# Layer-0 sums moved from VectorE to ScalarE, and two late tower groups kept off VectorE

## The diff under test

Four things. (1) From the fifth pair on, VectorE's reduction over d of layer 0 is left out; ScalarE makes that sum in 32 pieces, 16 ahead of the squares of the next pair and 16 behind them. In the fifth pair, VectorE reduces only what was left of layer 1 of the fourth. (2) For the sixth and the seventh tower group (numbers 5 and 6), VectorE's two instructions are left out. (3) TensorE makes their second hidden layer with units in partitions (8 matmuls of 128x128 in place of 16 of 64 by 256) and their score with 2 matmuls of one column. (4) ScalarE adds bias and relu in two instructions a group and copies the score out.

```diff
@@ -115,6 +115,9 @@
         own_acc = mlp[:, 0:UNITS]
         h1_acc = mlp.rearrange("p (m g) -> p m g", m=MLP1 // P)
         h2_acc = mlp[:, 0:MLP2]
+
+        h2_units = mlp[:, 0:MLP2 // P * GROUP].rearrange("p (m g) -> p m g", m=MLP2 // P)
+        score_acc = mlp[:, MLP2 // P * GROUP:MLP2 // P * GROUP + 1]
         score_last_acc = mlp[0:1, 0:GROUP]
         h1_last = [bank[:, 0:GROUP] for bank in sums]
         h2_last = [acc[n][:, 0:GROUP] for n in range(2)]
...
@@ -192,6 +196,8 @@
                 engine.wait_ge(summed2, p - 1)
             elif n == 1 and not (isinstance(p, int) and p < 4):
                 engine.wait_ge(summed1, p - 3)
+            elif n == 0 and not (isinstance(p, int) and p < 4):
+                engine.wait_ge(summed0, p - 3)
             else:
                 engine.wait_ge(reduced, p + n + 1)
...
@@ -516,11 +522,11 @@
 
                 act.wait_ge(relued[n], p + 1)
                 for r in some:
-                    piece = nc.scalar.activation(pieces_out[:, n - 1, DIM * r:DIM * r + DIM],
+                    piece = nc.scalar.activation(pieces_out[:, n, DIM * r:DIM * r + DIM],
                                                  y[n][:, DIM * r:DIM * r + DIM], ACT.Relu,
                                                  accum_out=zt[:, bass.ds(p + n, 1), n, r])
                 if some.stop == ROWS:
-                    piece.then_inc(summed2 if n == 2 else summed1, 1)
+                    piece.then_inc((summed0, summed1, summed2)[n], 1)
 
             def rectify_h1(g):
...
@@ -528,6 +534,16 @@
                 for m in range(MLP1 // P):
                     nc.scalar.activation(h1[:, m, :], h1_acc[:, m, :], ACT.Relu,
                                          bias=bt1_sb[:, m:m + 1]).then_inc(h1_ready, 1)
+
+            def rectify_h2(g):
+                act.wait_ge(h2_done, g + 1)
+                for m in range(MLP2 // P):
+                    nc.scalar.activation(h2[:, m, :], h2_units[:, m, :], ACT.Relu,
+                                         bias=bt2_sb[:, m:m + 1]).then_inc(h2_ready, 1)
+
+            def keep_score(g):
+                act.wait_ge(score_done, g - (OLAST - 2) + 1)
+                nc.scalar.copy(scores_sb[:, g:g + 1], score_acc).then_inc(mlp_free, 1)
 
             act.dma_start(pick_sb[:], pick).then_inc(pick_in, 16)
             act.dma_start(spread_sb[:], spread).then_inc(spread_in, 16)
...
@@ -565,7 +581,10 @@
 
             def both_layers(i, n):
                 p = pair(i, n)[0]
+
+                sums_of(0, p, range(ROWS // 2))
                 squares_of(i, n + 1)
+                sums_of(0, p, range(ROWS // 2, ROWS))
                 sums_of(2, p - 2)
                 relu0(i, n + 1)
                 relu1(i, n)
...
@@ -580,12 +599,18 @@
             for n in range(4, 7):
                 both_layers(ROUNDS, n)
             last = PAIRS - 1
-            sums_of(2, last - 2)
+            sums_of(0, last)
+            sums_of(2, last - 2, range(ROWS // 2))
+            rectify_h2(OLAST - 2)
+            sums_of(2, last - 2, range(ROWS // 2, ROWS))
+            keep_score(OLAST - 2)
             relu1(ROUNDS, 7)
             sums_of(1, last, range(ROWS // 2))
             rectify_h1(OLAST - 1)
             sums_of(1, last, range(ROWS // 2, ROWS))
+            rectify_h2(OLAST - 1)
             relu2(last - 1)
+            keep_score(OLAST - 1)
             sums_of(2, last - 1)
 
             act.wait_ge(prod_used, first2(last) + TS)
...
@@ -600,7 +625,7 @@
             for m in range(MLP2 // P):
                 act.wait_ge(h2_parts, m + 1)
                 nc.scalar.activation(h2[:, m, :], h2_last[m], ACT.Relu, bias=bt2_sb[:, m:m + 1]).then_inc(h2_ready, 1)
-            act.wait_ge(score_done, 1)
+            act.wait_ge(score_done, 3)
             nc.scalar.copy(score_last[:].rearrange("o (p c r) -> o c p r", p=2, c=2),
                            score_last_acc.rearrange("o (c p r) -> o c p r", p=2, c=2)).then_inc(score_ready, 1)
...
@@ -653,6 +678,11 @@
                                         y[0][:].rearrange("p (r d) -> p r d", d=DIM), AXX,
                                         ALU.add).then_inc(reduced, 1)
 
+            def reduce_1(p):
+                dve.wait_ge(relued[1], p + 1)
+                nc.vector.tensor_reduce(zt[:, p + 1, 1, :], y[1][:].rearrange("p (r d) -> p r d", d=DIM), AXX,
+                                        ALU.add).then_inc(reduced, 1)
+
             def reduce_together(p, layers):
 
                 for n in range(layers):
...
@@ -677,19 +707,14 @@
                     products(first1(p) + t, t, xrep[par], yrep1[par])
                     if t == 3 and group is not None:
                         finish(group)
-                    if t == 4:
-                        if isinstance(p, int) and p == HALVED + 1:
-                            reduce_together(HALVED, 2)
-                        elif not (isinstance(p, int) and p == HALVED):
-                            reduce_0(p)
-
-            def layer2(i, n, group=None):
+                    if t == 4 and isinstance(p, int) and p == HALVED + 1:
+                        reduce_1(HALVED)
+
+            def layer2(i, n):
                 p, _, _, par, half = pair(i, n)
                 dve.wait_ge(yrep2_in[par], REPLICATED * filled(par, half))
                 for t in range(TS):
                     products(first2(p) + t, t, xrep[par], yrep2[par])
-                    if t == 1 and group is not None:
-                        finish(group)
 
 
             dve.wait_ge(ids_first, 16)
...
@@ -731,12 +756,10 @@
             for n in range(4, 7):
                 both_layers(ROUNDS, n)
             last = PAIRS - 1
-            layer2(ROUNDS, 6, OLAST - 2)
+            layer2(ROUNDS, 6)
             dve.wait_ge(yrep2_in[1], REPLICATED * filled(1, last // 2))
             for t in range(TS - 1):
                 products(first2(last) + t, t, xrep[1], yrep2[1])
-                if t == 2:
-                    finish(OLAST - 1)
 
             dve.wait_ge(prod_used, 16 * PAIRS - RING)
             for s in range(SS):
...
@@ -918,6 +941,21 @@
                         mm = nc.tensor.matmul(h2_acc[some, :], h1[:, k, some], wt2_sb[:, k, :], start=(k == 0),
                                               stop=(k == MLP1 // P - 1))
                 mm.then_inc(h2_done, 1)
+
+            def hidden2_units(g):
+                pe.wait_ge(h1_ready, MLP1 // P * (g + 1))
+                for m in range(MLP2 // P):
+                    for k in range(MLP1 // P):
+                        mm = nc.tensor.matmul(h2_units[:, m, :], wt2_sb[:, k, P * m:P * m + P], h1[:, k, :],
+                                              start=(k == 0), stop=(k == MLP1 // P - 1))
+                mm.then_inc(h2_done, 1)
+
+            def scores(g):
+                pe.wait_ge(h2_ready, MLP2 // P * (g - (OLAST - 2) + 1))
+                for k in range(MLP2 // P):
+                    mm = nc.tensor.matmul(score_acc, h2[:, k, :], wt3_sb[:, k:k + 1], start=(k == 0),
+                                          stop=(k == MLP2 // P - 1))
+                mm.then_inc(score_done, 1)
 
             def next_layer0(i, n, t, sums_at, layer0_at):
                 for kk in sums_at.get(t, ()):
...
@@ -981,7 +1019,7 @@
                         if k == MLP1 // P - 1:
                             mm.then_inc(h2_parts, 1)
                 for k in range(MLP2 // P):
-                    pe.wait_ge(h2_ready, k + 1)
+                    pe.wait_ge(h2_ready, MLP2 // P * 2 + k + 1)
                     mm = nc.tensor.matmul(score_last_acc, wt3_sb[:, k:k + 1], h2[:, k, :], start=(k == 0),
                                           stop=(k == MLP2 // P - 1))
                 mm.then_inc(score_done, 1)
...
@@ -1073,8 +1111,18 @@
             for t in range(TS):
                 contract(first1(last), t, w1_sb, acc[1])
                 if t == 2:
-                    hidden2(OLAST - 2)
-            layer2(last - 1, OLAST - 1, OLAST - 1)
+                    hidden2_units(OLAST - 2)
+                if t == 5:
+                    scores(OLAST - 2)
+            pe.wait_ge(relued[2], last - 1)
+            for t in range(TS):
+                contract(first2(last - 1), t, w2_sb, acc[2])
+                if t == 1:
+                    hidden1(OLAST - 1)
+                if t == 4:
+                    hidden2_units(OLAST - 1)
+                if t == 6:
+                    scores(OLAST - 1)
             pe.wait_ge(relued[2], last)
             for t in range(TS):
                 contract(first2(last), t, w2_sb, acc[2], halves=(t == TS - 1))
```

More of the change, by code:

```diff
@@ L94, in cin_tower @@
         score_last = sb("score_last", [1, GROUP])
-        pieces_out = sb("pieces_out", [P, 2, HALF])
+        pieces_out = sb("pieces_out", [P, 3, HALF])
         banks = ctx.enter_context(nc.psum_tensor("banks", [P, 8, HALF], F32))
@@ L153, in cin_tower @@
         reduced = sem("reduced")
+        summed0 = sem("summed0")
         summed1 = sem("summed1")
```

## The computation

```python
e = jnp.stack([tbl_0[ids[:, 0]], ..., tbl_31[ids[:, 31]]], axis=1)   # B=1024, M=32, D=16
x0 = xk = e
outs = []
for W in (W0, W1, W2):
    xk = relu(jnp.einsum('bmd,bhd,mhk->bkd', x0, xk, W))              # k = 64 units
    outs.append(jnp.sum(xk, axis=2))                                  # the sum over d
z = jnp.concatenate(outs, axis=1)                                     # 192
h = jnp.concatenate([z, dense_ctx], axis=1)                           # 208
h = jnp.maximum(h @ W_top1 + b_top1, 0.0)                             # 512
h = jnp.maximum(h @ W_top2 + b_top2, 0.0)                             # 256
y = h @ W_top3                                                        # 1
```

## Where the time went without the edit

| what | value |
|---|---|
| time, median of 3 runs | 624.59 us (624.1 to 625.1) |
| the profiled execution: its time, its span | 624.11 us, 622.3 us |
| granted TensorE clock, whole span | 1.0 |
| busy: PE, DVE, ACT, POOL | 604.6, 586.4, 266.2, 430.0 us |
| products, 128x2048 on DVE: count, mean of one | 255, about 2284 ns |
| DVE idle ahead of its ring products (L612), whole span | 1.6 us |
| 240 to 320 us: PE, DVE, ACT busy | 80.00, 79.73, 43.33 us |
| 600 to 622 us: PE, DVE busy | 19.06, 14.56 us |
| start of the tower's first hidden layer on PE, three groups | 403.83, 476.13, 548.42 us |
| a contracted product on PE (8 matmuls) in the chain | 1.72 us |
| pieces of 128x16 on ACT (L519): count, mean of one | 800, 204 ns |

### Profiler output for the unedited kernel

How to read it: one execution, slowest core, us unless ns; L and a number is a source line. 1 busy time by engine, 2 the same in 40 slices (tenths; PEclk the granted TensorE clock), 3 DMA queues, 4 the chain that set the end, 5 groups by cost and what they waited for, 6 DMA issues and landing times.

```text
span 622.3 us, 11697 instructions
## 1 busy us (share of the span) xinstructions
PE 604.6 (97%) x3762; PEld 255.9 (41%) x3764; DVE 586.4 (94%) x307; ACT 266.2 (43%) x1772; POOL 430.0 (69%) x262
## 2 busy tenths in 40 slices
PE   6899999999999999999999999999999999999998
PEld 2555656554334333433334333333333333343334
DVE  1489999999999999999999999999999999999995
ACT  0303020222174644817365471736457182654541
POOL 5778788788888888888888888888888870000000
PEclk9999999999999999999999999999999999999999
DMA  6547347657748185573918467391856739184300
GB/s 216 151 147 207 121 119 248 207 137 259 233 112 290 46 252 169 172 250 98 299 44 259 155 191 235 89 300 59 237 171 179 243 102 284 48 249 157 77 4 0
DMA packets 61013, 106.07 MB, mean 170 GB/s; under 512 B 16417, under 2 KB 28306, under 8 KB 60962
## 3 DMA queue, kind: packets, MB, share of 16 engines
q1 hardware_dynamic: 48306, 97.34, 49.2%
q10 hardware_dynamic: 4464, 6.01, 3.6%
q0 software_dynamic: 8192, 2.11, 3.0%
HBM read 72.68 MB, written 2.10 MB: 120 GB/s over the span
## 4 chain that ended last, share of the span: by engine, by line
PE 80%; DVE 11%; issue 3%; POOL 2%; DMA 2%; ACT 1%; SPq 1%; DVEq 0%
PE banks L896 52%; PE banks L784 8%; PE banks L869 7%; DVE prod L612 6%; PE banks L765 5%; DVE prod L624 4%; PE banks L795 2%; POOL emb L253 2%; PE banks L907 2%; PE banks L918 1%; DMA xrep<-x_scratch 1%; SPq L291 1%; DMA emb<-in_table,rows_sb 1%; ACT squares L437 0%; DMA x_scratch<-emb 0%
## 5 line engine op out<-in xcount | busy, mean ns | idle before, releaser
L253 POOL DMA_INDIRECT emb<-in_table,rows_sb x256 | 429.5, 1678 | 77.9 <-issue 77.6
L612 DVE TENSOR_TENSOR prod<-xrep,yrep 128x2048 f32<-128x2048 f32 x207 | 457.6, 2284 | 1.6 <-PE banks L896 1.6
L896 PE MATMUL banks<-prod,w_sb 128*64 128x512 f32 x1664 | 375.1, 594 | 3.7 <-DVE prod L612 2.1
L896 PEld LDWEIGHTS banks<-prod,w_sb 128*64 128x64 f32 x1664 | 116.4, 137 | 231.4 <-issue 203.7
L519 ACT ACTIVATE pieces_out<-y_all 128x16 f32<-128x16 f32 x800 | 159.0, 204 | 1.3
L519 ACT ACTIVATION_READ_ACCUMULATOR pieces_out<-y_all (+1 forms) x800 | 152.2, 190 | 0.0
L437 ACT ACTIVATE squares<-banks 128x1024 f32<-128x1024 f32 x60 | 58.2, 1024 | 83.3 <-PE banks L765 83.3
L869 PE MATMUL banks<-prod,w_sb 128*64 128x256 f32 x768 | 87.1, 381 | 2.9 <-DVE prod L624 1.9
L624 DVE TENSOR_TENSOR prod<-xrep,banks 128x2048 f32<-128x2048 f32 x28 | 62.0, 2279 | 12.2 <-DMA xrep<-x_scratch 12.2
L869 PEld LDWEIGHTS banks<-prod,w_sb 128*64 128x64 f32 x768 | 53.7, 137 | 35.5 <-issue 7.4
L784 PE MATMUL banks<-squares,w_sb 128*64 128x512 f32 (+1 forms) x272 | 63.6, 568 | 0.2 <-ACT squares L447 0.2
(11 more groups left out here) (51 smaller groups left out, 110.7 us busy)
## 6 DMA issues: line engine op xcount, KB each, us to landing
xrep<-x_scratch SPq DMA_DIRECT2D x112, 512.0 KB, 6.9
yrep<-y_all SPq DMA_DIRECT2D x94, 256.0 KB, 4.5
xrep<-x_scratch SPq DMA_DIRECT2D x32, 256.0 KB, 4.2
emb<-in_table,rows_sb POOLq DMA_INDIRECT x256
yrep<-y_all ACTq DMA_DIRECT2D x10, 256.0 KB, 4.4
yrep<-y_all SPq DMA_DIRECT2D x14, 128.0 KB
x_scratch<-emb SPq DMA_DIRECT2D x52, 32.0 KB
w_sb<-in_w ACTq DMA_DIRECT2D x2, 512.0 KB, 5.7
```

The lines of the kernel that those rows point to most:

```text
L253: nc.gpsimd.indirect_dma_start(emb[slot][:, j * DIM:j * DIM + DIM], None, table, bass.IndirectOffsetOnAxis(ap=rows_sb[:, JS * p + j:JS * p ...
L612: nc.vector.tensor_tensor(prod[t % RING][:], xr[:, t:t + 1, :].to_broadcast([P, SS, COLS]), yr[:], ALU.mult).then_inc(prod_ready, 1)
L896: mm = nc.tensor.matmul(to[UNITS * c:UNITS * c + UNITS, :], w[:, t, s, :], prod[t % RING][:, s, HALF * c:HALF * c + HALF], start=(t == 0 a ...
```

## Measured

Run time went up by 0.67%.

The changed kernel is slower: 629.12 us (median of 18 runs, 625.03 to 630.75) against 624.55 us; the ratio is 1.0067, 95% interval 1.0056 to 1.0077. The profiled execution took 627.85 us with a span of 625.8 us, 3.5 us more than the 622.3 us of before, and a mean granted TensorE clock of 0.995 (1.0 is 2.4 GHz all the time).

What follows compares the result with a forecast made beforehand. TensorE was taken to bound the kernel up to 564 us, VectorE from there to the end. One reduction and two finishes (2.4 us) plus VectorE's lead (1.3) make 3.7 us off 624.6: 620.9 us, range 619.6 to 622.8.

Steps and rivals of the forecast that it cites:

- ScalarE's room: Each pair: 6.4 us of pieces fit, 3.2 ahead of the squares; the second 3.2 delay layer 0's relu some 0.2 us.
- TensorE sets the middle: Up to 564 us: TensorE sets the pace, 72.3 us per two pairs; taking 0.6 us a pair off VectorE shortens nothing.
- VectorE's lead: At 564 us: what VectorE can be ahead by, 1.45 us less about 0.15 for the semaphore, gains 1.3 us.
- the ring of four buffers: Up to 564 us: VectorE's products made ahead for TensorE; the ring's four places limit how far VectorE runs ahead.
- the one reduction behind 564 us: From 564 us on, where the chain goes through VectorE: one reduction taken out gains 0.60 us.
- The two finishes: From 564 us on: two VectorE finishes of the tower taken out, 0.90 us each, shorten the end.
- the new tower matmuls: Last stage, groups 5 and 6 on TensorE: no longer than the old; group 5's score may hold TensorE half a microsecond.
- Its way to the other side: Pieces ahead of squares make TensorE wait 0.3 us over 11 pairs, more in the last stage: 626.5 us; slower had chance 0.05.

Runs made afterwards that it cites:

- the tower part alone: Kernel before with only groups 5 and 6 taken off VectorE, layer 0's sums still on VectorE: 623.82 us, ratio 0.9978.
- the two with the sums part alone: Kernel before with layer 0's sums in pieces on ScalarE, old tower: 16 ahead of squares, 628.95 us (1.0067); 16 ahead of layer 2's relu, 623.15 us (0.9977).

## Looking back

### Why the prediction was wrong

It said 620.9 us, 3.7 us less than before; measured were 629.1 us against 624.6 before, outside its range and on the other side.

**The main cause.** 16 layer-0 pieces, 3.2 us, now stand ahead of the squares that ScalarE makes for TensorE, and at two places ScalarE reaches them late already: behind four transfers that it issues at 163 us (3.8 us), and behind the jump of its loop at 310 us, where it stood idle for 4.8 us. TensorE, which paces the middle, waited 1.2 us and 2.8 us for squares. With the pieces put behind the squares in the loop position of these two places alone (and so in pair 12 too), the kernel took 622.6 us instead of 629.1. With only the jump taken away, by writing ScalarE's loop out, it took 622.85 us. No run took the transfers away; that the first wait stands behind them is read from the chain.

**The step that failed** was the one on ScalarE's room: it idled 12.8 us in two pairs ahead of the squares, so 3.2 us a pair fit. That was read from one stretch, 403 to 476 us, and holds there (6.5 us of idle time are left in two pairs). It was taken for every pair. But before the change ScalarE's jump already cost 5.0 us at 313 us; no row of a quiet pair shows it, ScalarE's own waits of the whole span in the trace of before do (14.5 us in five idle times released by nothing, the longest 5.0 us, and that at 163 us 4.4):

```profile
ACT own L433 <- issue: 14.5, 5, 5.0
```

An average of two pairs can't tell whether the one pair with the hidden delay has room.

**The clock** was not in the sum. The mean granted TensorE clock was 0.998 in the executions of before and 0.994 in those of the change, which by the span is some 2.3 us, an estimate. The waits of 4.1 us, less the 2.6 us won at the end, and these 2.3 make 3.8 of the 4.6 us that the change lost; the rest is open. The one execution of the change at full clock took 625.03 us, 0.7 more than before at full clock. With layer 0's sums moved and VectorE's finishes kept (628.95 us) the trace shows one way: behind TensorE's 2.8 us of standing the clock was 0.72 in the next 6 us, and 1.6 us were lost in two groups of matmuls. That the changed kernel's own executions at 0.992 (7 of 18, none of 46 of before) fell there too is likely, but its one trace did not catch it. Writing out ScalarE's loop brought the mean back to 0.9985, so most of the fall goes with the wait behind the jump.

**TensorE sets the middle, and VectorE's lead is all that is won there**: right. With its reductions gone VectorE only runs ahead until the ring of four buffers stops it. In a quiet stretch TensorE's pace did not change (408.44 to 480.73 us, 72.3 us for two pairs as before). That lead and the one reduction behind 564 us were put at 1.9 us; with the sums moved, 16 pieces ahead of the relu of layer 2 in place of the squares, and VectorE's finishes kept, the kernel was 2.1 us faster at full clock, and by the traces 1.8 us were won from the tower step at 548 us to the last relu (64.4 us, 66.2 before).

**The two finishes, 1.8 us**: mis-sized. The prediction held the new tower matmuls to be no longer than the old. They took 1.98 us and, for the score, 0.54 us a group, where the old took 1.73 us: 0.8 us more a group, 1.6 us in the last stage. There TensorE has little to spare, and it took over the end. By the traces, taking these two groups off VectorE shortened the stretch from 548 us to the last relu by 0.8 us, alone (66.2 to 65.4) and on top of the moved sums (64.4 to 63.6); the medians at full clock, of few runs, say 1.4 and 0.4. So even without a wait in the middle the gain is 2.5 to 2.8 us (621.83 us with the pieces ahead of layer 2's relu and 621.48 us with them behind the squares at the two places, against 624.31 us at full clock), not 3.7.

**Its way to the other side**, pieces ahead of the squares that make TensorE wait in each pair, named the right engine and wait, but spread it over all pairs (0.3 us each) and gave it little weight. It came at two places, 4.1 us together, with the clock behind it.

The Trainium skill has a mechanism for the jump: "Runtime: NRT & Kernel Launch", section "Instruction fetch mechanics", states that a taken branch whose target is not in the window of code that the engine holds forces a transfer of it before the engine can go on. The traces agree in kind: 4.8 to 5.1 us of idle time at ScalarE's jump in each trace with the loop, none with it written out. That the idle time is such a transfer, no trace here shows.

### What to carry to other kernels

Room on an engine is per place, not per average: before work is put ahead of something that the pacing engine waits for, look at the iteration that crosses a loop's jump and at the one that follows transfers which that engine issues itself. If work fits in an ordinary iteration, put it ahead of the engine's longest wait and not behind it (here ahead of layer 2's relu, where ScalarE idled 14.8 us in two pairs): the same 16 pieces moved there turned 0.7% slower into 0.4% faster. Work that is taken off one of two nearly equal engines pays only until the other one is reached, and what the replacement costs that other one counts in full.

### What the runs showed of the hardware

- ScalarE stands about 5 us at the jump of its loop (384 pieces and 40 other compute instructions in the body of the changed kernel; 5.0 us also in the kernel before, with 256 pieces); with the loop written out it loses nothing there, though its program is longer.
- 8 matmuls of 128 columns with 128x128 weights took 1.98 us, and 8 of 256 columns with 128x64 weights 1.73 us (the profile has two records for each, 16 and 16; so the old layer is 8 matmuls with 128x64 weights, and not the 16 that the description of the change says). Half the columns did not make them shorter. The weight loads of 128x128 take 191 ns each in the profile, those of 128x64 137 ns; that these set the pace is likely, not shown.
- In the profiled executions of the whole change and of the two kernels with moved pieces and the new tower, the clock fell in the last hidden layer (3.20 us for 1.81); in those of the tower part alone, the written-out loop, the two with the sums part alone and before it did not. Why is open. So is a fall at 15 to 18 us in the changed kernel's trace (in that with the pieces behind the squares too), behind 1.95 us in which TensorE waited for weights that came late; that cost at most 0.5 us.
